# A convolutional GRU context kernel: another order for the weight splits, the first two steps and the pieces of the input

### Which function is being tuned?

```python
B, C, H, W = 8, 128, 32, 32
def gru_step(x, h, wih, whh):
    gi, gh = x @ wih.T, h @ whh.T                  # three gates each: r, z, n
    r, z = sigmoid(ir + hr), sigmoid(iz + hz)
    n = tanh(i_n + r * h_n)
    return (1 - z) * n + z * h
def direction(xs):                                 # scan over 32 lines, h0 = 0
    out = gru_step(x_line, h)                      # ctx: one line of 8 x 32 positions
    h = tanh(conv1d(out, cw, 3 taps) + cb)
x_n = group_norm(x, 32 groups)                     # mean and variance of each image's group
ctx_above = direction(rows of x_n, downwards)      # k = 0
ctx_below = direction(rows of x_n, upwards)        # k = 1
ctx_left  = direction(columns of x_n, from the right)   # k = 2
out = x + w_comb @ concat(ctx_above, ctx_below, ctx_left) + b_comb
```

### Which lines change?

The weights of "in", "rec" and "conv" of directions 0 and 1 were scaled in place by GpSimd, copied to HI by ScalarE, and then subtracted by GpSimd. GpSimd now writes the scaled weights to a buffer of their own, ScalarE scales in its copy (from the loaded weights), and two of the six units go to VectorE. The first blocks, up to (1, 0), are written out as `opening()` on TensorE, VectorE and ScalarE; in them three rows and a strip of the input, a fifth piece, weights and the cores of the images have a new order. Rings now split their column strips first, and each input product waits for the count of the last piece that its line meets. TensorE runs four warming products more before the second spread and seven rather than four after the shift.

```diff
-FRONT_WARM, CHAIN_WARM, LAST_WARM = 12, 4, 4
+FRONT_WARM, CHAIN_WARM, LAST_WARM = 12, 4, 7
 def ring_pieces(i):
...
+    columns = [Cells((lo, middle), (width - 2, width)), Cells((middle, end), (width - 2, width))]
+    rows = [Cells((row, row + 1), (0, width - 2)) for row in (lo, end - 1, lo + 1, end - 2)]
+    return [columns[0], rows[0], columns[1], rows[1], rows[2], rows[3]]
+FIRST_ROWS = [Cells((row, row + 1), (0, W)) for row in (0, H - 1, 1, H - 2)]
+FIRST_STRIP = Cells((2, H - 2), (W - 2, W))
+AHEAD_PIECES = FIRST_ROWS[0:3] + [FIRST_STRIP] + FIRST_ROWS[3:]
 def pieces_of_blocks():
+    first = ring_pieces(1)
+    found = {(1, 1): first[0:2], (1, 2): first[2:4], (2, 0): first[4:5], (2, 1): first[5:6]}
     for i in range(2, RINGS):
-        first = DIRS * (2 * i - 2) + 1
         for n, cells in enumerate(ring_pieces(i)):
-            found[divmod(first + n, DIRS)] = [cells]
+            found.setdefault(divmod(DIRS * (2 * i - 2) + n, DIRS), []).append(cells)
+def pieces_until(rows, cols):
+    return max(n + 1 for n, cells in enumerate(PIECES) if cells.meets(rows, cols))
-POOL_UNITS = ("in 0", "rec 0", "conv 0", "in 1", "rec 1", "conv 1")
-DVE_UNITS = ("in 2", "conv 2", "rec 2", "comb")
-UNITS_IN_BLOCK = {(0, 2): ("conv 2",), (1, 0): ("rec 2",), (4, 0): ("comb",)}
+POOL_UNITS = ("in 0", "rec 0", "conv 0", "in 1")
+DVE_UNITS = ("conv 1", "rec 1", "in 2", "conv 2", "rec 2", "comb")
+COMB_BLOCK = UNROLLED - 1, 1
...
 # GpSimd
-                nc.gpsimd.tensor_tensor(out=merged(w32[:, lo:hi, :]), in0=merged(w32[:, lo:hi, :]),
+                nc.gpsimd.tensor_tensor(out=w_scaled32[:, unit, :], in0=merged(w32[:, lo:hi, :]),
                                         in1=w_scale[:, n:n + 1].to_broadcast([C, GATES * C]), op=ALU.mult) \
...
 # ScalarE
             def weights_hi(unit):
-                if unit < len(POOL_UNITS):
-                    act.wait_ge(w_scaled, unit + 1)
...
+                act.wait_ge(scale_done, 1 if n < SET_GROUPS[0][1] else 2)
+                nc.scalar.activation(w_parts[:, HI, lo:hi, :], w32[:, lo:hi, :], ACT.Copy,
+                                     scale=w_scale[:, n:n + 1]).then_inc(w_hi_done, 1)
...
             magnitude_sums(1)
-            weights_hi(0)
             image_moments(ACT_IMAGES[0])
-            for unit in range(1, 3):
+            for unit in range(2):
                 weights_hi(unit)
             image_moments(ACT_IMAGES[1])
-            for unit in range(3, len(POOL_UNITS)):
+            for unit in range(2, UNITS.index("in 2")):
                 weights_hi(unit)
...
+            def opening():            # ScalarE
+                gates(0, 0); new_value(0, 0); gates(1, 0); context_hi(0, 0); new_value(1, 0)
...
+                hidden(1, 0); hidden_hi(1, 0); gates(0, 1)
+                x_hi(FIRST_ROWS[3], 2)
+                gates(2, 0); new_value(2, 0)
...
 # VectorE
             spread()
+            weights_lo(UNITS.index("conv 1"))
             variance()
+            sets_peak(1)
             shift()
...
 # TensorE
             turn_sums(1)
+            warm(CHAIN_WARM)
+            spread_peaks(1)
             pe.wait_ge(x_factor, 1)
             warm(LAST_WARM)
-            spread_peaks(1)
...
-                    pe.wait_ge(x_lo_done, splits_before(t, j))
...
+                    if first:
+                        unit_ready(f"in {k}")
+                        pe.wait_ge(x_hi_done, needed)
+                    else:
+                        pe.wait_ge(x_lo_done, needed)
...
+            def opening():            # TensorE
+                input_products(0, 0)
+                input_products(1, 0)
+                input_products(0, 1)
+                unit_ready("conv 0")
+                convolution(0, 0)
+                unit_ready("conv 1")
+                convolution(1, 0)
+                unit_ready("rec 0")
+                hidden_products(0, 1)
+                input_products(2, 0)
+                input_products(1, 1)
+                unit_ready("rec 1")
+                hidden_products(1, 1)
+                unit_ready("conv 2")
+                convolution(2, 0)
+                input_products(2, 1)
```

More of the change, by code:

```diff
@@ L57, in __init__, with meets @@
         self.rows, self.cols = slice(*rows), slice(*cols)
+    def meets(self, rows, cols):
+        return (self.rows.start < rows.stop and rows.start < self.rows.stop
+                and self.cols.start < cols.stop and cols.start < self.cols.stop)
 def ring_pieces(i):
[L62 to L68, removed]
@@ L69, in ring_pieces @@
-    middle = (top + end) // 2
-    return rows + [Cells((top, middle), (width - 2, width)), Cells((middle, end), (width - 2, width))]
+    lo, end, width = 2 * i, H - 2 * i, W - 2 * i
+    middle = (lo + end) // 2
+    columns = [Cells((lo, middle), (width - 2, width)), Cells((middle, end), (width - 2, width))]
+    rows = [Cells((row, row + 1), (0, width - 2)) for row in (lo, end - 1, lo + 1, end - 2)]
+    return [columns[0], rows[0], columns[1], rows[1], rows[2], rows[3]]
 RINGS = H // 4
-FIRST_RING = ring_pieces(0)
+FIRST_ROWS = [Cells((row, row + 1), (0, W)) for row in (0, H - 1, 1, H - 2)]
@@ L77, in pieces_of_blocks @@
+FIRST_STRIP = Cells((2, H - 2), (W - 2, W))
+AHEAD_PIECES = FIRST_ROWS[0:3] + [FIRST_STRIP] + FIRST_ROWS[3:]
 def pieces_of_blocks():
-    pieces = ring_pieces(1)
-    found = {(1, 0): pieces[0:2], (1, 1): pieces[2:4], (1, 2): pieces[4:5], (2, 0): pieces[5:6]}
+    first = ring_pieces(1)
+    found = {(1, 1): first[0:2], (1, 2): first[2:4], (2, 0): first[4:5], (2, 1): first[5:6]}
     for i in range(2, RINGS):
-        first = DIRS * (2 * i - 2) + 1
         for n, cells in enumerate(ring_pieces(i)):
-            found[divmod(first + n, DIRS)] = [cells]
+            found.setdefault(divmod(DIRS * (2 * i - 2) + n, DIRS), []).append(cells)
@@ L85, in pieces_of_blocks @@
     return found
 SPLIT_IN_BLOCK = pieces_of_blocks()
-def splits_before(t, j):
-    return len(FIRST_RING) + sum(len(pieces) for block, pieces in SPLIT_IN_BLOCK.items() if block < (t, j))
-POOL_UNITS = ("in 0", "rec 0", "conv 0", "in 1", "rec 1", "conv 1")
-DVE_UNITS = ("in 2", "conv 2", "rec 2", "comb")
+PIECES = AHEAD_PIECES + [cells for block in sorted(SPLIT_IN_BLOCK) for cells in SPLIT_IN_BLOCK[block]]
+def pieces_until(rows, cols):
+    return max(n + 1 for n, cells in enumerate(PIECES) if cells.meets(rows, cols))
@@ L98 @@
+POOL_UNITS = ("in 0", "rec 0", "conv 0", "in 1")
+DVE_UNITS = ("conv 1", "rec 1", "in 2", "conv 2", "rec 2", "comb")
 UNITS = POOL_UNITS + DVE_UNITS
-UNITS_IN_BLOCK = {(0, 2): ("conv 2",), (1, 0): ("rec 2",), (4, 0): ("comb",)}
-CORE_ON_ACT = {(0, 1): (5,), (0, 2): (6, 7)}
-CORE_ON_DVE = {(0, 0): (0,), (0, 1): (1, 2), (0, 2): (3, 4)}
+COMB_BLOCK = UNROLLED - 1, 1
 def build(nc, x_d, w_d, bias_d, out_d):
@@ L160, in build @@
         w32 = stored[:, 4 * half:4 * half + 2 * BLOCKS * C].bitcast(f32).rearrange("p (n c) -> p n c", n=BLOCKS)
+        w_scaled32 = stored[:, half // 2:half // 2 + 2 * len(POOL_UNITS) * GATES * C].bitcast(f32) \
+            .rearrange("p (u c) -> p u c", u=len(POOL_UNITS))
         unused = x_rows[:].rearrange("p a h v b w -> p a (h v b w)")
@@ L252, in column_cells, with blocks @@
             return pair_column[0]
-        def blocks(eng, block):
-            for t in range(UNROLLED):
+        def blocks(eng, block, start):
+            for t in range(1, UNROLLED):
                 for j in range(DIRS):
-                    block(t, j)
+                    if (t, j) >= start:
+                        block(t, j)
             with eng.Fori(0, PAIRED) as i:
@@ L389, in _ @@
                 pool.wait_ge(w_hi_done, unit + 1)
-                nc.gpsimd.tensor_tensor(out=merged(w_parts[:, LO, lo:hi, :]), in0=merged(w32[:, lo:hi, :]),
+                nc.gpsimd.tensor_tensor(out=merged(w_parts[:, LO, lo:hi, :]), in0=w_scaled32[:, unit, :],
                                         in1=merged(w_parts[:, HI, lo:hi, :]), op=ALU.subtract) \
@@ L470, in _ @@
                 normalise(b, edges)
-            for cells in FIRST_RING[0:2]:
+            for cells in AHEAD_PIECES[0:3]:
                 x_hi(cells, 1)
-            for b in ACT_NORMED:
-                normalise(b, strip)
             act.wait_ge(bias_loaded, 16)
@@ L513, in steps @@
                 now, nxt, before = lagged(t, j, 0), lagged(t, j, -1), lagged(t, j, 1)
-                starting = is_first(t)
                 if isinstance(t, int):
@@ L518, in steps @@
                         x_hi(cells, 3)
+                    if (t, j) == COMB_BLOCK:
+                        weights_hi(UNITS.index("comb"))
                 if exists(now[1]):
@@ L521, in steps @@
                     new_value(*now)
[L522 to L526, removed]
+                if exists(before[1], STEPS - 2):
                     hidden(*before)
@@ L529, in steps @@
                     gates(*nxt)
[L530 to L537, removed]
                 if exists(now[1]):
@@ L540, in steps @@
```

(124 more changed lines are left out.)

### What does the profiler show before the change?

One profiled execution on the slowest core, in us unless ns is written; L12 is line 12 of the kernel. 1 busy time (PEld: TensorE's weight loads), 2 busy tenths in 40 slices (PEclk: granted clock), 3 DMA queues, 4 the chain that ended last, 5 costly groups with the idle time before them and its releaser, 6 DMA issues.

```text
span 377.6 us, 7679 instructions
## 1 busy us (share of the span) xinstructions
PE 339.0 (90%) x2718; PEld 265.1 (70%) x2718; DVE 294.2 (78%) x776; ACT 258.2 (68%) x584; POOL 14.3 (4%) x28
## 2 busy tenths in 40 slices
PE   0356869997999999999999999999999999999995
PEld 0113647776777777777888888888888888884442
DVE  1817577987888888889888888888888888887432
ACT  4557566777777777777777777777777777775700
POOL 2560000000000000000000000000000000000000
PEclk9996878999999999999999999999999999999999
DMA  7800000000000000000000000000000000000554
GB/s 305 348 0 1 3 0 2 0 2 0 3 1 2 2 1 2 2 1 2 2 1 2 0 0 0 0 0 0 0 0 0 0 0 0 0 0 2 167 143 136
DMA packets 10212, 10.63 MB, mean 28 GB/s; under 512 B 464, under 2 KB 8784, under 8 KB 10192
## 3 DMA queue, kind: packets, MB, share of 16 engines
q1 hardware_dynamic: 10192, 10.36, 8.0%
HBM read 6.16 MB, written 4.19 MB: 27 GB/s over the span
## 4 chain that ended last, share of the span: by engine, by line
PE 69%; DVE 16%; ACT 7%; issue 2%; POOL 2%; DMA 2%; POOLq 0%; SPq 0%; ACTq 0%
PE rz_bank L806 19%; PE conv_bank L806 13%; PE rz_bank L809 9%; PE n_bank L806 8%; PE conv_bank L809 7%; ACT rz L481 4%; PE n_bank L809 4%; DVE npre L692 2%; DVE context L685 2%; DVE npre L704 2%; DVE ctx_store L697 2%; DVE x_rows L610 2%; DVE nval L677 2%; DVE rz L715 2%; DVE h_parts L709 2%
## 5 line engine op out<-in xcount | busy, mean ns | idle before, releaser
L806 PE MATMUL conv_bank<-ctx_store,w_parts 128*128 (+1 forms) x558 | 108.8, 276 | 2.2 <-issue 2.2
L806 PE MATMUL rz_bank<-x_rows,w_parts 128*128 128x256 f16 (+1 forms) x384 | 84.7, 283 | 12.0 <-DVE x_rows L610 11.6
L806 PE MATMUL rz_bank<-h_parts,w_parts 128*128 128x256 f16 x372 | 77.5, 276 | 0.0
L481 ACT ACTIVATE rz<-rz_bank,descale 128x512 f32<-128x512 f32 x96 | 66.0, 687 | 16.0 <-PE rz_bank L806 8.0
L493 ACT ACTIVATE nval<-npre 128x256 f32<-128x256 f32 x93 | 38.7, 416 | 54.7 <-DVE npre L704 54.7
L692 DVE SCALAR_TENSOR_TENSOR npre<-n_bank,descale,rz 128x256 f32<-128x256 f32 x93 | 45.0, 484 | 33.9 <-ACT rz L481 33.9
L809 PE MATMUL conv_bank<-ctx_store,w_parts 128*128 (+1 forms) x279 | 67.4, 277 | 0.0
L806 PEld LDWEIGHTS conv_bank<-ctx_store,w_parts 128*128 128x128 f16 x558 | 55.2, 99 | 11.2 <-issue 2.5
L498 ACT ACTIVATE hval<-conv_bank,biases,descale 128x256 f32<-128x256 f32 x93 | 52.3, 562 | 11.9 <-PE conv_bank L806 11.1
L806 PEld LDWEIGHTS rz_bank<-x_rows,w_parts 128*128 128x128 f16 x384 | 37.7, 98 | 28.1 <-DVE x_rows L610 21.1
L809 PE MATMUL rz_bank<-x_rows,w_parts 128*128 128x256 f16 (+1 forms) x192 | 54.3, 283 | 0.0
(11 more groups left out here) (91 smaller groups left out, 413.1 us busy)
## 6 DMA issues: line engine op xcount, KB each, us to landing
x<-x_dram SPq DMA_DIRECT2D x8, 512.0 KB, 8.4
out_dram<-x_rows SPq DMA_DIRECT2D x8, 512.0 KB, 3.2
ctx_store<-weights_dram SPq DMA_DIRECT2D x3, 576.0 KB, 5.0
ctx_store<-weights_dram SPq DMA_DIRECT2D x1, 192.0 KB, 12.1
biases<-biases_dram SPq DMA_DIRECT2D x1, 2.0 KB, 11.7
```

The source lines that it names most:

```text
L481: nc.scalar.activation(rz[k][:].rearrange("p g c -> p (g c)"), rz_bank[k][:], ACT.Sigmoid, scale=gate_scale(k)).then_inc(sig_done[k], 1)
L806: last = nc.tensor.matmul(out, w_block(HI, k, n), parts(hi_or_lo), start=start, stop=stop and hi_or_lo == LO, skip_group_check=True)
```

### How fast was the old version?

| | |
|---|---|
| time, median of 3 | 380.04 us (379.86 to 380.16) |
| profiled execution | 380.04 us, its span 377.6 us |
| PE / DVE / ACT / POOL busy in the span | 339.0 / 294.2 / 258.2 / 14.3 us |
| PE, DVE, ACT busy in 130:330 us | 198.04, 175.35, 149.93 of 200 us, granted clock 1.00 |
| PE busy and granted clock in 20:30, 30:40, 40:50, 50:60 us | 5.12, 6.94, 7.80, 7.99 of 10 us; 0.91, 0.67, 0.84, 0.73 |
| PE busy in the seven stretches of 10 us from 60 to 130 us | 9.49, 9.64, 8.04, 9.54, 9.19, 9.71, 9.40 us |
| one instruction: ACT sigmoid / tanh / copy to HI; DVE per gate step | 687 / 416 to 562 / 421 ns; 415 to 484 ns |
| GpSimd: scaling a weight unit / its LO part / the power of the variance | 0.82 / 0.91 / 1.65 us |

### What did the forecast say?

The prediction took TensorE, busy 198 of 200 us from 130 us on, as the bound, so only the front and waits could gain: 6 + 6.5 + 3 - 1.5 = 14 us, so 366 us, range 361.5 to 370.5.

### What happened to the run time?

Change in run time: -6.8%.

The kernel after took 354.12 us (353.98 to 354.31) against 380.1 us, a ratio of 0.9317 (0.9301 to 0.9333): 26 us less, where 14 were forecast.

What follows compares the result with a forecast made beforehand.

Steps and rivals of the forecast that it cites:

- the front: Before TensorE's steady stream: every microsecond by which TensorE comes sooner into that stream is one microsecond of the end.
- The start: First term, VectorE's waits for the mean product and for GpSimd before the shift both go: about 2.8 + 3.3 = 6 us.
- The opening: Second term, TensorE from first product to convolution (1, 1): 28.4 us becomes about 21.5 us, gain 6.5 us.
- The waits for pieces: Third term, 4.7 us between 60 and 130 us: most goes with rings three or four blocks ahead, counted 3 us.
- The cost that was set against it: Pieces packed two to a block around step 2, and the combination's weights put into step 14: about 1.5 us lost.
- The way to the other side: In the opening, queued weights and image cores idle TensorE, clock drops; opening 36 us, end 382 us; slower given 0.03.

### Why was the prediction right on the front and wrong on the time?

- The forecast was 366 us from four terms, 6 us from an earlier start, 6.5 from the opening, 3 from waits for pieces, less 1.5 for crowded blocks. The kernel took 354.12 instead of 380.1 us. Of the 25.3 us in the profiled spans, 13.5 are gained up to convolution (1, 1), in the start and the opening, and 11.8 in steps 1 to 13, where TensorE no longer waits for pieces that it doesn't need. The direction and the front were forecast right; the term for the waits was a quarter of what it measured, and it was put on the wrong part of the change. (A step here is one round of three blocks, one for each direction.)

- The start: right. The shift of the normalisation moved from 28.83 to 21.75 us, 7.1 us, where 2.8 + 3.3 = 6 were forecast. The mean product came 2.84 us sooner because ScalarE's second image no longer waits behind copies for GpSimd, and the wait for GpSimd's weight units fell from 4.97 to 0.24 us. The 1 us more is in two small VectorE instructions, told below. All this is read from the rows; no run changed the start alone.

- The opening: right in size. Followed through by the durations of the rows it was forecast at 21.5 us; it took 22.58 instead of 28.39. With start and opening new, but the later waits, the order of the rings and the place of the combination's weights old, the kernel took 364.5 us. How much of the 5.8 us is the new order of the calls stays open: exact waits put alone into the kernel before already shorten this stretch to about 25.2 us, and no kernel with the new opening was run without exact waits in it. That the front as a whole came within 1 us of its forecast is in part luck: the first product came 7.7 us sooner (23.89 instead of 31.55 us), 1.7 more than forecast, and the opening gained 0.7 less.

- The waits for pieces: this step failed, in size and in mechanism. The prediction read 4.7 us of waits between 60 and 130 us, expected most to go because the rings now come three or four blocks ahead, and counted 3 us. It became 11.1 us in steps 2 to 13, and 11.8 with step 1, and the earlier pieces are not what brought it. The main cause is that TensorE had to wait, before every input product, for all pieces split in earlier blocks, needed or not, and so ran in a loop with VectorE and ScalarE of 3.3 us a block instead of its own 3.01. The change makes each of these waits ask only for the last piece that the product's line meets, and the prediction didn't name that. With the old wait alone put back into the kernel after, it took 365.16 us instead of 354.12, though the pieces came as early as ever; with the exact wait alone put into the kernel before, that took 369.23 instead of 380.1.

- Two readings also kept the figure small. First, the wait table counts only visible idle time. A row of a matmul lasts 0.27 us, but the next starts 0.11 us after it, so a pause of up to 0.16 us stays inside a row and counts as busy. That is why the 974 matmuls of these steps had 113.05 us of busy time before and 108.39 after: of 11.11 us lost, 6.45 were idle and 4.66 hid. The Trainium skill, "Perfetto Trace Analysis", section "Per-instruction lifecycle", says that the profiler estimates the end of a matmul from its size and does not observe it. By the formulas of the Trainium skill, "TensorE: Matmul & The Clock Gate", sections "Single matmul latency" and "Back-to-back issue gap", an estimate for 256 columns at full clock is (398 + 256) / 2.4 = 272 ns for one matmul and 256 / 2.4 + 2.5 = 109 ns from start to start; the page gives the second for isolated matmuls and warns of other gaps in a stream with weight loads. The rows of this case, with a weight load for each matmul, agree with both (0.27 and 0.11 us).

- Second, "From 130 us on TensorE is busy 198 of 200 us, so the later loop and the end stay as they are" took an average over two regimes for one. Steps 8 to 12 of the kernel before, after 131 us, still took 9.65 to 10.07 us, and only from step 13 on 9.03. The pieces of the input end there too; the waits had to be followed to 180 us, not to 130. The five steps from 131 to 180 us took 49.41 us, 4.3 more than five of 9.03, where the forecast had no gain at all.

- The cost that was set against it, 1.5 us for pieces packed two to a block and for the combination's weights in a late block, came to 0.3: step 1 took 9.37 us where the steps after it take 9.03, and the step in which those weights now stand took 9.03. They were dear at their old place: step 3 took 11.34 us before, with the weights ahead of a piece in VectorE's queue, and 10.18 with them in the same block but behind the piece. The second kernel has the new start and opening too, so that the place is the cause is read from the rows and not shown by a run of its own.

- The new order of the pieces (strips first, a block sooner), on which the prediction had put the gain, is worth 2.7 us behind exact waits: 356.81 us without it. Without exact waits it is worth nothing (365.16 with it, 364.2 without).

- The way to the other side, a slower opening at the lower clock, did not come about. A single stretch at the lower clock was left in it, from about 42.3 to 45.8 us, after an idle of 2.17 us. The longer warming had little part in that: without the eleven warming products before the first input products the kernel took 354.81 us.

### What carries over to other kernels?

Make a wait ask for the item that its reader needs (here 11 us), and not for all that the producer has done; in an in-order queue an unneeded wait holds up everything behind it, and where the producer waits for that in turn, a small piece of work becomes the beat of a loop. Judge a pipelined engine not by its busy share or its wait table but by the time that a fixed amount of work takes (here a step: 9.7 to 10.1 us against 9.03), and follow it to the step where it changes. Work that nobody waits for is better placed behind the piece that somebody waits for, even within one block; that last advice rests on rows and not on a run.

### What did the runs show of the hardware?

Two VectorE instructions of 128 x 8 elements were four times as long while GpSimd worked. VectorE's timeline of the kernel before:

```profile
21.77 0.66 DVE L582 TENSOR_TENSOR dev<-dev 128x8 f32<-128x8 f32 x1
22.47 0.75 DVE L583 TENSOR_TENSOR dev<-dev,meanvar 128x8 f32<-128x8 f32 x1
```

GpSimd's timeline of the kernel before:

```profile
21.50 0.91 POOL L390 TENSOR_TENSOR w_parts<-ctx_store,w_parts 128x384 f16<-128x384 f32 x1 [1.59 <-ACT w_parts L437]
22.37 0.82 POOL L385 TENSOR_TENSOR ctx_store<-ctx_store,w_scale 128x384 f32<-128x384 f32 x1
```

VectorE's timeline of the kernel after, where GpSimd was idle from 18.90 to 20.06 us:

```profile
18.94 0.17 DVE L598 TENSOR_TENSOR dev<-dev 128x8 f32<-128x8 f32 x1
19.14 0.17 DVE L599 TENSOR_TENSOR dev<-dev,meanvar 128x8 f32<-128x8 f32 x1
```

These two long instructions of the kernel before end at 22.43 and 23.22 us, within 0.03 us of the ends of GpSimd's (22.41 and 23.19), as if each had waited for the other engine's instruction to finish; together they lost 1.1 us of the start. In the kernel before with exact waits alone they took 0.75 us each and again ended 0.02 us after GpSimd's. VectorE's instruction just ahead of them, of the same 128 x 8 elements but with one of its inputs in PSUM, took 0.16 us beside the same GpSimd instruction. No run isolates it, so the cause is argued, not shown. The Trainium skill, "GPSIMD Engine Reference", section "Specifications", says that GpSimd's SBUF interfaces are shared with VectorE and contended by VectorE instructions with two SBUF inputs; both of the long instructions have two, and the trace agrees.

TensorE's clock: in the run without the eleven late warming products, after an idle of 1.94 us, the next 28 matmuls ran at a granted clock of 0.50 throughout (5.72 us). After the pause of 2.17 us in the opening of the kernel after, TensorE's timeline shows the first products still 0.11 us apart and only later ones 0.21 to 0.22, which is the spacing of the lower clock:

```profile
41.50 0.27 PE L848 MATMUL conv_bank<-ctx_store,w_parts 128*128 128x256 f16 x1 [2.17 <-ACT hval L495]
41.60 0.27 PE L851 MATMUL conv_bank<-ctx_store,w_parts 128*128 128x256 f16 x1
...
43.36 0.42 PE L851 MATMUL rz_bank<-h_parts,w_parts 128*128 128x256 f16 x1
43.58 0.42 PE L848 MATMUL rz_bank<-h_parts,w_parts 128*128 128x256 f16 x1
```

The granted clock was 1.00 from 41.50 to 42.30 us, 0.55 from 42.30 to 43.10 and 0.50 from 43.18 to 45.80. So the products right after a pause are not always the ones that run at the lower clock: here it fell while TensorE was at work again.
